# Set-up of layer 0 merged into its first batches: compact convolution taps in row groups, last keys between row rounds

## What was changed

The identity block and the set-up block are gone; their work stands inside the block of layer 0. The taps come as 32 x 4 x 32 blocks on the diagonal, not as zero-padded 128 x 128 ones, and each product takes 32 rows and writes to a bank of its own row group. VectorE copies five of the eight results and ScalarE three. `last_keys` is split in four parts that stand between the row rounds of batch 0, whose order is now both heads' tiles 0 to 2 first, then tile 3. `wvo` is folded ahead of row round 2 of batch 0; the biases and `wf` are folded in the turn of batch 0, among the row rounds of batch 1. x of batch 0 is loaded first.

```diff
-        load_shared(nc, ctx, ins, g)
-        setup_layer0(nc, ins, g, xin, x_last, wq, wckv, wf, wvo, x_bias, kv_bias, last_bias, fold_t, mid_t, mask_s, mask_m, pick_max,
-                     pick_last, parity, x_in, last_in, tables_in)
+        taps = sb("taps", [P, KT, CF, 32])
+        def conv_bank(w, r):
+            return pb[4 * w + r][:, :].rearrange("p (j f c) -> p j f c", j=CF * KT, f=KT)
+        def conv_out(w, r):
+            cols = wckv[:, :, :, D * w:D * (w + 1)].rearrange("p i k (f n) -> p (i k) f n", f=KT)
+            return cols[:, :, :, 32 * r:32 * (r + 1)]
@@ block.sync
+            sp.dma_start(xin[:, 0, :, :], ins["x"][0]).then_inc(x_in[0].sem, 16)
+            sp.dma_start(taps[:, :, :, :], ins["taps"]).then_inc(conv_in.sem, 16)
+            sp.dma_start(wkv_t[:, :, :, :], ins["wkv_t"]).then_inc(conv_in.sem, 16)
+            sp.dma_start(ident[:, :], ins["ident"]).then_inc(ident_in.sem, 16)
+            sp.dma_start(wq[:, :, :], ins["wq"]).then_inc(wq_in.sem, 16)
...
             load_weight(0)
             load_ctx(0)
             load_residual(0)
+            sp.dma_start(wout_t[:, :, :], ins["wout_t"]).then_inc(fold_in.sem, 16)
...
@@ block.gpsimd
+                if b == 0:
+                    pool.wait_ge(bias_spread.sem, 3)
                 pool.tensor_tensor(xr, xr, x_bias[:, :, :], ALU.add).then_inc(bias_added.sem, 1)
...
+            pool.memset(half[:, :], -0.5).then_inc(half_set.sem, 1)
+            pool.memset(ones[:, :], 1.0).then_inc(half_set.sem, 1)
+            pool.wait_ge(half_set.sem, 2)
             pool.memset(raw[FR[-1]:P, (FT - 1) * D:FT * D], 1.0).then_inc(raw_padded.sem, 1)
@@ block.scalar
+            def copy_conv(w, r):
+                act.wait_ge(conv_folded.sem, w + 1)
+                act.activation(conv_out(w, r), conv_bank(w, r), ACT.Copy).then_inc(conv_copied.sem, 1)
...
             normalise(0)
+            copy_conv(0, 3)
+            copy_conv(1, 2)
+            copy_conv(1, 3)
             columns(0)
             queries(0)
+            act.wait_ge(tables_in.sem, 16 * 4)
             keys(0)
@@ block.tensor
-            def row_round(b, f, tiles):
-                n = 2 * f + (tiles[0] == TT - 1)
+            def row_round(b, n, f, tiles):
...
-                    pe.wait_ge(k_ended.sem, k_ended.at(b, 1))
...
+                if tiles[0] == TT - 1:
+                    pe.wait_ge(k_ended.sem, k_ended.at(b, 1))
...
+            def fold_conv(w):
+                for e in range(KT):
+                    for f in range(KT):
+                        for r in range(4):
+                            out = conv_bank(w, r)[:, e:CF * KT:KT, f, :]
+                            last = pe.matmul(out, wkv_t[group(r), w, f, P * e:P * (e + 1)], taps[group(r), f, :, :], start=True, stop=True,
+                                             skip_group_check=True)
+                last.then_inc(conv_folded.sem, 1)
...
+            def fold(out, lhs, rhs):
+                for e in range(KT):
+                    for f in range(KT):
+                        last = pe.matmul(out[:, D * e:D * (e + 1)], lhs[:, f, P * e:P * (e + 1)], rhs[:, f, :], start=f == 0, stop=f == KT - 1)
+                return last
+            def fold_biases():
+                for f in range(KT):
+                    pe.matmul(TA[0:1, 0:D], b_out[:, f:f + 1], four[:, f, :], start=f == 0, stop=f == KT - 1)
+                for f in range(KT):
+                    pe.matmul(TB[:, 0:D], bv[:, f:f + 1].broadcast_to([P, P]), wo_t[:, f, :], start=f == 0, stop=False)
+                pe.matmul(TB[:, 0:D], ones[0:1, :], bo[:, :], start=False, stop=True).then_inc(bias_folded.sem, 1)
+            pe.wait_ge(conv_in.sem, 32)
+            for w in range(2):
+                fold_conv(w)
+            pe.wait_ge(ident_in.sem, 16)
+            pe.wait_ge(conv_copied.sem, 8)
             columns(0)
             pe.wait_ge(set_up.sem, 1)
             pe.wait_ge(xt_done.sem, xt_done.at(0, KT))
             keys_values(0, range(CF))
+            pe.wait_ge(wq_in.sem, 16)
             for f in range(KT):
                 queries(0, f)
-            last_keys()
+            turn_last()
             turn_keys(0)
-            pe.wait_ge(tables_in.sem, 16 * 7)
-            row_round(0, 0, (0, 1, 2))
+            last_keys_values((0, 1))
+            pe.wait_ge(tables_in.sem, 16 * 4)
+            pe.wait_ge(masks_set.sem, 1)
+            row_round(0, 0, 0, (0, 1, 2))
+            last_keys_values((2, 3))
+            row_round(0, 1, 1, (0, 1, 2))
             columns(1)
-            for f, tiles in ((0, (3,)), (1, (0, 1, 2)), (1, (3,))):
-                row_round(0, f, tiles)
+            turn_last_keys()
+            pe.wait_ge(vo_in.sem, 32)
+            pe.wait_ge(kl_done.sem, 2)
+            fold(PV, wv, wo_t).then_inc(wvo_folded.sem, 1)
+            row_round(0, 2, 0, (3,))
+            row_round(0, 3, 1, (3,))
             for b in range(B):
...
                 if b:
                     project_z(b - 1)
+                else:
+                    pe.wait_ge(fold_in.sem, 16 * 8)
+                    pe.wait_ge(half_set.sem, 2)
+                    fold_biases()
                 if more:
-                    row_round(b + 1, 0, (0, 1, 2))
+                    row_round(b + 1, 0, 0, (0, 1, 2))
                 if b:
                     pe.wait_ge(zs_done.sem, zs_done.at(b - 1, 2))
+                else:
+                    pe.wait_ge(bias_spread.sem, 3)
                 if b + 2 < B:
                     columns(b + 2)
...
+                else:
+                    pe.wait_ge(kpad_done.sem, kpad_done.at(b + 1, 2))
+                    fold(KV, wout_t, four).then_inc(wf_folded.sem, 1)
                 if more:
-                    row_round(b + 1, 1, (0, 1, 2))
+                    row_round(b + 1, 2, 1, (0, 1, 2))
@@ block.vector
+            def spread_bias():
+                dve.wait_ge(bias_folded.sem, 1)
+                dve.tensor_copy(x_bias[:, :, :], TB[:, 0:D].unsqueeze(1).broadcast_to([P, TT, D])).then_inc(bias_spread.sem, 1)
+                dve.wait_ge(bias_spread.sem, 1)
+                w = x_bias[0:1, 0, 0:NCOS]
+                dve.scalar_tensor_tensor(w, TA[0:1, 0:NCOS], float(S), w, ALU.mult, ALU.add).then_inc(bias_spread.sem, 1)
...
             moments(0, 0, bn, aggr)
+            shifts(0)
+            for w, r in ((0, 0), (0, 1), (0, 2), (1, 0), (1, 1)):
+                copy_conv(w, r)
             last_rows()
-            shifts(0)
+            tables()
+            moments(1, 0, bn, aggr)
             last_normalised()
-            moments(1, 0, bn, aggr)
-            dve.wait_ge(tables_in.sem, 16 * 7)
+            dve.wait_ge(tables_in.sem, 16 * 4)
+            dve.wait_ge(set_up.sem, 3)
             keys_values(0)
+            turn_last()
+            shifts(1)
+            scalars()
+            maxima(0, 0, 0, (0, 1, 2))
+            last_keys_values()
+            maxima(0, 1, 1, (0, 1, 2))
             last_keys()
-            dve.wait_ge(set_up.sem, 3)
-            shifts(1)
-            for f in range(KT):
-                maxima(0, f, (0, 1, 2))
-                maxima(0, f, (3,))
+            copy_wvo()
+            maxima(0, 2, 0, (3,))
+            maxima(0, 3, 1, (3,))
             minus_maxima(0)
+            lam_and_clip()
...
                 turn_n(b, 2)
+                if b == 0:
+                    spread_bias()
...
+                if b == 0:
+                    copy_wf()
...
@@ host
-    taps = np.zeros((P, CF, KT, P), f)
+    taps = np.zeros((P, KT, CF, 32), f)
     conv = a["L0_attn_conv_w"].reshape(H0, DH0, DH0, CF)
     for h in range(H0):
         k, r = divmod(h * DH0, P)
-        taps[r:r + DH0, :, k, r:r + DH0] = conv[h].transpose(1, 2, 0)
+        taps[r:r + DH0, k, :, r % 32:r % 32 + DH0] = conv[h].transpose(1, 2, 0)
```

More of the change, by code:

```diff
@@ L186, in build @@
                 fp4_ffn(nc, ins, out, g)
[L189 to L209, removed]
 def layer0_mixing(nc, ins, g):
@@ L298, in layer0_mixing @@
         w_turned, w_copied = sem("w_turned"), sem("w_copied")
+        wkv_t = sb("wkv_t", [P, 2, KT, D])
+        taps = sb("taps", [P, KT, CF, 32])
+        wout_t, four = sb("wout_t", [P, KT, D]), sb("four", [P, KT, D])
+        wv, wo_t = sb("wv", [P, KT, D]), sb("wo_t", [P, KT, D])
+        b_out, bv, bo = sb("b_out", [P, KT]), sb("bv", [P, KT]), sb("bo", [1, D])
+        m1, picks = sb("m1", [P, P + P // CF]), sb("picks", [P, 4, P])
+        m = sb("d_mask", [P, P])
+        lqk, prod = sb("lqk", [P, 4, DH1]), sb("lprod", [P, 2, DH1])
+        raw_exp, exps = sb("raw_exp", [P, 4]), sb("exps", [P, 4])
+        ident_in, conv_in, masks_in = sem("ident_in"), sem("conv_in"), sem("masks_in")
+        wq_in, vo_in, fold_in, small_in = sem("wq_in"), sem("vo_in"), sem("fold_in"), sem("small_in")
+        half_set, ident16_set, masks_set = sem("half_set"), sem("ident16_set"), sem("masks_set")
+        conv_folded, conv_copied = sem("conv_folded"), sem("conv_copied")
```

(91 more changed lines are left out.)

136 lines of the change are left out of this document (13 added, 123 removed).

## The program it belongs to

```python
# layer 0 attention: keys and values compressed by a grouped convolution, causal in groups of CF
q, k, v = split(layernorm(x) @ Wqkv)             # x: (8, 512, 256)
k = conv1d(k, conv_w, stride=4, groups=16) + conv_b   # (8, 128, 256)
v = conv1d(v, conv_w, stride=4, groups=16) + conv_b
k, v = concat(null_k, k), concat(null_v, v)
out = softmax(mask(q @ k.T * 256 ** -0.5)) @ v
out = real(fft(fft(out @ W_out + b_out, axis=-1), axis=-2))
# layer 0 cross attention: each query sees exactly one key, so it is c @ Wv.T @ Wo.T + biases
# then the int8-quantised feed-forward (its scale needs the peak over all batches), then layer 1
```

## The kernel as it stood

| | |
|---|---|
| time, median of 3 runs | 679.37 us (677.89 to 715.82) |
| profiled execution | 679.08 us; span of the slowest core 677.4 us (all cores 672.5 to 677.4) |
| mean granted TensorE clock | 0.883 on that core |
| busy: PE, DVE, ACT, POOL | 532.5, 481.2, 241.2, 243.4 us |
| first load of `setup_layer0` issued | 3.16 us |
| statistics of batch 0 start | 27.08 us |
| first turning product of batch 0 | 32.80 us |
| granted clock, 24 to 33, 33 to 40, 40 to 56, 56 to 70 us | 0.65, 0.50, 0.99, 0.67 |
| busy PE, 40 to 56 us | 15.69 us |

### One profiled run, no edit

The page is one execution under the profiler, slowest core; times in us unless marked ns, Lnnn a source line. Parts: engine busy times, 40 slices in busy tenths (PEclk is TensorE's granted clock), DMA queues, the critical chain, the costliest instruction groups (busy, mean ns, idle before and its releaser), DMA issues. The chain is left out here.

```text
span 677.4 us, 9471 instructions; the slowest of 8 cores (672.5 to 677.4 us)
## 1 busy us (share of the span) xinstructions
PE 532.5 (79%) x3512; PEld 292.4 (43%) x3512; DVE 481.2 (71%) x961; ACT 241.2 (36%) x387; POOL 243.4 (36%) x230
## 2 busy tenths in 40 slices
PE   4597989888969989999968428597568789963895
PEld 4343445453634536464615313343233244532563
DVE  2503857679596895969698966599675989965682
ACT  0112343526125351534434018588530066202121
POOL 0200231707118071534446237477220044431241
PEclk9787898999879998999969559799859899978798
DMA  7621020201202010010100019310000000000000
GB/s 209 195 61 33 2 72 2 94 1 52 86 1 93 1 63 1 1 63 1 64 0 1 0 33 297 95 32 0 2 0 0 1 2 1 1 1 0 0 0 32
DMA packets 16003, 27.04 MB, mean 40 GB/s; under 512 B 3877, under 2 KB 9934, under 8 KB 15830
## 3 DMA queue, kind: packets, MB, share of 16 engines
q1 hardware_dynamic: 15958, 26.45, 12.4%
HBM read 25.38 MB, written 1.33 MB: 39 GB/s over the span
## 5 line engine op out<-in xcount | busy, mean ns | idle before, releaser
L444 POOL TENSOR_SCALAR_AFFINE_SELECT pt<-pt 128x1024 f32<-128x1024 f32 x64 | 70.8, 1127 | 164.7 <-ACT pt L528 164.5
L895 DVE TENSOR_REDUCE top<-psum 128x8 f32<-128x264 f32 (+1 forms) x64 | 50.3, 827 | 45.3 <-PE psum L658 45.2
L528 ACT ACTIVATE pt<-psum 128x1024 f32<-128x1024 f32 x64 | 62.1, 1022 | 56.7 <-PE psum L685 56.7
L621 PE MATMUL psum<-wckv,xt 128*128 128x512 f32 x128 | 69.1, 679 | 0.8 <-ACT xt L500 0.8
L621 PEld LDWEIGHTS psum<-wckv,xt 128*128 128x128 f32 x128 | 38.1, 314 | 21.6 <-issue 12.6
L1359 POOL TENSOR_TENSOR h<-up,gate 128x512 f32<-128x512 f32 x32 | 40.8, 1293 | 17.8 <-ACT up L1524 12.2
L707 PE MATMUL psum<-pt,v 128*32 128x512 f32 x256 | 36.7, 646 | 12.5 <-POOL pt L444 9.6
L683 PE MATMUL psum<-qt,kpad 32*128 32x512 f32 x256 | 39.2, 684 | 2.3 <-ACT pt L528 2.3
L1518 ACT ACTIVATE gate<-psum,sw 128x512 f32<-128x512 f32 (+1 forms) x48 | 33.1, 691 | 17.8 <-PE psum L1481 13.2
L653 PE MATMUL psum<-kpad,qt 32*128 32x258 f32 (+3 forms) x512 | 30.3, 351 | 8.8 <-DVE top L895 2.9
L925 DVE STREAM_TRANSPOSE nt<-psum 128x512 f32<-128x512 f32 x32 | 22.6, 706 | 17.0 <-PE psum L707 16.8
(11 more groups left out here) (352 smaller groups left out, 1129.2 us busy)
## 6 DMA issues: line engine op xcount, KB each, us to landing
xin<-in_x SPq DMA_DIRECT2D x8, 512.0 KB, 6.7
ctx_t<-in_ctx_t SPq DMA_DIRECT2D x8, 512.0 KB, 5.5
xres<-in_x_mirrored SPq DMA_DIRECT2D x8, 512.0 KB, 4.8
rot<-in_rot SPq DMA_DIRECT2D x1, 1024.0 KB, 11.4
raw_weight<-in_l0f_down SPq DMA_DIRECT2D x1, 704.0 KB, 8.0
f_raw<-in_l1f_down SPq DMA_DIRECT2D x1, 704.0 KB, 9.9
raw_weight<-in_l0f_gate SPq DMA_DIRECT2D x1, 640.0 KB, 4.3
raw_weight<-in_l0f_up SPq DMA_DIRECT2D x1, 640.0 KB, 4.4
```

The source lines that it names most:

```text
L444: pool.affine_select(out=p, in_=p, pattern=[[0, 2], [1, S]], compare_op=ALU.is_ge, fill=0.0, base=1, channel_multiplier=-CF).then_inc(mask ...
L528: act.activation(pt[:, n % 2, 2 * i:2 * i + 2, :], quad[:, 2 * i:2 * i + 2, :], ACT.Exp, scale=D ** -0.5)\
L621: last = pe.matmul(KV[:, :], xt[:, k, i:i + CF * (NC - 1) + 1:CF], wckv[:, i, k, :], start=i == 0 and k == 0, stop=i == CF - 1 and k == KT ...
L895: last = dve.tensor_reduce(top[:, t, :, 2 * f:2 * f + 2], quad[:, :, OFF[t]:OFF[t] + 2 * nk].rearrange("p r (e k) -> p r e k", e=2), AX.X, ...
```

## On the chip

Change in run time: -3.5%.

The changed kernel takes 659.0 us (median; 652.33 to 660.61) against 679.37: ratio 0.9649, 95% interval 0.9578 to 0.9721, or 655.5 us on the scale of the median before. The profiled execution took 652.33 us, its slowest core spans 650.6 us, and its granted clock is 0.913 on that core.

What follows compares the result with a forecast made beforehand. The prediction took the kernel, where the change acts, as latency-bound by a chain of load, fold, normalise and turn. It summed 679.4 - 20 - 1.3 + 4.5 = 662.6 and predicted 662.5 us, range 656.5 to 669.

Steps and rivals of the forecast that it cites:

- The start: Up to batch 0's first key product, at 35.55 us before: sum near 15.5 us after the change, so 20 us go.
- a convolution of 3 us: Ahead of the first turning: row-group convolution, a quarter of the depth, four side by side, estimated 3 us, hidden behind statistics.
- ScalarE's three copies: Ahead of the first turning: of eight convolution copies (0.69 each) on two engines, ScalarE's three delay turning by about 2 us.
- The earlier issue of the loads: At the kernel's start: all loads start near 0.8 us instead of 3.16; x and weights expected by 5 to 7 us.
- The row rounds: From batch 0's to batch 1's first product: last keys' 7.04 us fill row-maxima waits, 1.89 us fold enters; 1.3 us gained.
- The price in batch 0: Batch 0's last third: bias products (about 2.9 us, 1.2 hidden), spread wait, VectorE adds, output-weight fold (1.89); 4.5 us given back.
- a wait for the spread: Batch 0's last third: TensorE waits for the 1.23 us spread and two small VectorE adds before it may turn batch 2.
- The feared way to slower: Batch 0: scattered early work keeps TensorE at the lower clock, eating 20 us and ending at 682 us; slower 0.03.

## Looking back

### Why the prediction was right in direction and wrong in size

The forecast was 662.5 us with a range of 656.5 to 669. The median is 659.0 us, and the ratio of 0.9649 puts the time at 655.5 us, below the range.

**Main cause.** The change makes the kernel 3.5% faster, because the first key product of batch 0 starts at 15.5 us instead of 36.6 (medians of the eight cores). All later work waits for that product. With the folds, the full-size taps and the whole last keys all put back into the merged block, it starts at 28.9 us. So 7.7 of the 21.1 us belong to the block itself, with statistics and normalisation running beside the convolution, and 13.4 to the later folds and the compact taps. The traces show where the time went (medians): the convolution starts 1.3 us earlier (8.24 against 9.58), takes 6.0 us less (3.79 against 9.84), from its end to the turning of x pass 1.55 us instead of 14.35, and from there to the key product 1.9 instead of 2.75. With the folds alone put back first, the start is 10.9 us later and the kernel takes 0.9795 of the time before instead of 0.9649. With the full-size taps alone put back, the start is 6.2 us later and the ratio 0.9703. Alone the two cost 17.1 us of the start, together 13.4: they overlap.

**The start: forecast 20 us, measured 21.1.** The forecast was worked out on core 5, whose key product stood at 35.55 us; there it fell to 16.29, by 19.3 us. The size was right, the path was not, so the size was in part luck. The prediction said that the statistics set the start, hide a convolution of 3 us, and that ScalarE's three copies delay the turning by 2 us. The trace of core 5 shows x normalised at 10.09 us and the turning at 13.57, waiting for the copies behind the convolution, which end on VectorE at 13.47; ScalarE's last copy was done before. With the weights loaded ahead of x the start was 3.1 us later, because then the statistics were last (2.3 us), and the turning itself ran at the lower clock level (0.8 us): the two chains end close together, so an estimate by either comes near. The convolution took 3.80 us on core 5: its compact passes all ran at the lower clock level (416 ns each), while most of the full-size ones before ran at the upper (275 ns). The earlier issue of the loads gave little by itself. They start 2.4 us earlier, but x is in front, and the convolution starts at 8.23 us instead of 9.28.

**The row rounds: forecast 1.3 us, measured 5.4 us (4.3 to the first key product of batch 1, 1.1 behind it).** This is the step that failed. The row rounds are the four groups of products behind the first key product, whose row maxima VectorE computes while TensorE waits. The prediction let the split last keys fill some of these waits, charged the 1.89 us fold that came in, and put the clock at nothing. Two things were mis-sized. From the first key product of batch 0 to its first scores TensorE on core 3 was idle for 6.6 us before and 2.75 after, 3.85 us less; that already pays for the fold twice. And the same products, the fold left out, kept TensorE busy for 32.75 us before and 29.9 after (31.85 less 1.95 for the fold), 2.85 us less, because the granted clock, which the prediction named as unreadable, rose. Less 1.95 us for the fold that makes 4.75 us, all that core 3 won here. Over the row rounds and the next key products of core 3 the clock was 0.81 and 0.75, with the first four key products of batch 1 at 3.41 us, and after it was 1.00 and 2.11 us. With the last keys alone put back in one piece the two stretches, up to the first key product of batch 1 and from there to the first scores of batch 0, were 33.2 and 5.9 us again, as before (33.6 and 5.8). Four useless products added to that kernel in the same waits brought the second back to 4.74 us on every core and shortened the first by 1.0 us, although they add 3.94 us of work. That shows the clock's part apart from the useful work. The Trainium skill (TensorE: Matmul & The Clock Gate, The HAM clock gate) puts it so: "the default state is throttled, and activity releases the throttle". The traces agree, with 0.69 over 49.5 to 55 us behind the 2.05 us wait of one core where the last keys are whole, and 4.74 us to the scores on all cores where useless products stood in the waits. The wait alone does not fix it: another core waited 2.04 us there and shows 1.00 behind it.

**The price in batch 0: forecast 4.5 us, measured 2.45.** This is the stretch from the first scores of batch 0 to those of batch 1, into which the bias products, their spread and the output weight's fold came. The prediction counted 4.8 us of products, 1.2 us hidden and a wait for the spread. The products and the wait came as forecast: 4.4 us from start to start (67.85 to 70.3 and 75.08 to 77.0 on core 3) and 0.96 us. But two waits of TensorE vanished where one was counted. The waits of core 3 in this stretch, before (94 to 111 us) and after (67.9 to 86 us):

```profile
PE psum L653 <- DVE s_last L898: 1.4, 1, 1.4
PE psum L653 <- ACT pt L528: 1.2, 1, 1.2
PE psum L695 <- DVE nt L925: 0.6, 1, 0.6
```

```profile
PE psum L661 <- DVE x_bias L1225: 1.0, 1, 1.0
PE psum L746 <- DVE nt L1033: 0.6, 1, 0.6
```

The output weight's fold stands where TensorE waited 1.4 us for the row maxima of batch 1. TensorE was busy for 34.1 us instead of 30.0 and idle for 1.7 instead of 3.35: 4.1 more less 1.65, which is 2.45. With all folds put back to the front the turn took 33.35 us again, the time of the kernel before, so the 2.45 us are theirs.

**The sum.** Forecast 20 + 1.3 - 4.5 = 16.8 us; measured 21.1 + 5.4 - 2.45 = 24.0, all of it ahead of the first score of batch 1. In the medians all three terms missed to the same side: the waits that the moved work fills were counted too low in the last two, and the clock was left out. The totals moved by 20.4 us in the median and by 23.8 in the ratio. The feared way to slower, a low clock through batch 0, came for its beginning only: every core ran part of the first key products at the lower level (0.50 over 16.3 to 17.3 us on core 1; on core 3, where the column reads 1.00, 1061 ns a product up to 19.3 us and 592 from 20.6), as before the change, and none fell again before the first score of batch 1.

**What stays open.** How the 7.7 us of the single block divide into barriers, load order and statistics beside the convolution was not tried. In the trace of the kernel with folds, full-size taps and whole last keys put back, 5.5 of the 7.7 us lie between the end of the convolution and the turning (8.9 us instead of 14.35). The totals of the changed kernel scatter by 8 us over three executions, and what the landmarks show comes from the fastest of them; where the scatter lies is not known. Why one core showed 1.00 behind a wait behind which others fell stays open too.

### What to carry to other kernels

In this kernel nothing overlapped the pipeline's set-up and its first turn: leave ahead of the first product only what it needs, and put the rest into waits that the trace lists by name. Count each such wait before charging the moved work; here 2.6 us of waits in one turn and 3.9 in another were there to be filled. Where TensorE waits in short gaps, filling them can also keep its granted clock: that alone took the stretch behind the last row round from 5.9 to 4.7 us.

### What the hardware showed that I had not expected

- Useless products shortened the kernel's early part: 3.94 us of them added, first score of batch 1 from 91.3 to 88.6 us (0.7 us of that already at the start).
- A convolution of 64 passes, 32 rows deep and in four row groups, takes 3.80 us against 9.18 at 128 rows, 2.4 times less, yet at equal clock 3.9 times as many passes start per microsecond: the compact passes ran at the lower level (416 ns each), most of the full-size ones at the upper (275 ns, and 421 ns for the first).
- The clock column reads 1.00 from the start of the span, although the first products last as long as at a recorded 0.50: 421 ns up to 13.9 us and 275 from 15 us on in the kernel before, 1061 ns up to 19.3 us and 592 from 20.6 in the changed one, all on core 3 at a column of 1.00. At the start of a span the durations of equal products tell the level, not the column.
